# The one-hot of the nodes in a graph attention kernel: made on ScalarE in ten activations instead of one comparison on VectorE

## The chip, the cores and the metric

One core of a Trainium2 chip runs the whole program. The metric is the device time of one execution in microseconds (us), lower is better. GpSimd is called POOL in the rows, VectorE DVE, ScalarE ACT, TensorE PE (its weight loads PEld) and SyncE SP; a q behind the name (SPq) is the engine's queue.

## What is computed

One block of a graph transformer on 6250 nodes of 256 features, with 206,250 edges sorted by destination:

```
xn  = layernorm(x)
x   = x + GAT(xn, edges) + linear_attention(xn)
x   = x + MoE(layernorm(x))          # 2 of 8 experts, the same two for all tokens
```

The change touches the graph attention alone. Cut to what matters it is

```
h = (xn @ W.T).reshape(n, 8, 32)
enc = relu(edge_attr @ edge_W.T + edge_b)                      # 206250 x 256
alpha = leaky(a_src.h[src] + a_dst.h[dst] + sum(enc * h[dst], -1))
ex = exp(alpha - segment_max(alpha, dst)[dst])
out = segment_sum(ex * h[src], dst) / segment_sum(ex, dst)     # per head
```

The kernel brings `h[dst]` to the edges by a matmul with a one-hot matrix: the rows of the nodes of a piece of edges are in a window in SBUF, and the column of an edge in the one-hot has a 1 where its node stands. Making this one-hot matrix, `MT`, is the operation in question.

## The kernel before

**Stages.** A first stage normalises x and writes a table of node rows to HBM (`node_table`, 272 floats a node) and a table of the same rows cut into three bf16 parts (`window_table`). The linear attention follows. Then the edges are loaded as 110 rows of 1875 and turned into tables. Then comes the loop over the groups, from about 390 to 2930 us of the profiled execution, which is the part of the kernel that the change is in. The experts follow.

**The loop.** There are G = 110 groups of J = 15 tiles of T = 125 edges. A group has BN = 5 pieces of BT = 3 tiles (375 edges); the destinations of a piece lie in a window of WN = 42 nodes, and as the window has three bf16 parts, it takes WR = 126 partitions. A step works on three groups at once: gx, whose scores are computed, gy = gx - 1, whose softmax and messages are computed, and the group before it (`late`), whose last two pieces are summed. A step goes through u = 0 to 7, a pair of tiles each (the last has one). The order of the work on each engine is the order of the code; all waits are on semaphores.

For gx, in each u:
- TensorE (`tiles`, lines 971 to 983) computes the edge encoding into `encP` and, with `MT` as the stationary operand, the node rows into `hdP`. `encP` has one buffer of a pair: the next pair waits for ScalarE's encode (`f_relu`) and for VectorE's products (`f_prod`).
- ScalarE (`encode`, line 1205) takes the Relu of the encoding into `er`.
- VectorE (`product`, 1563, then `add_up`, 1569) multiplies the two and sums by head.

For gy, VectorE computes the scores at u = 0 (`scores`, 1577 and 1579, after the wait for the group's 15 gathers), running maxima over the edges at u = 0 to 2 (1600 to 1630, with small transposes on TensorE and copies on ScalarE between them: 1192, 1196, 1199), the shift at u = 3 (1635), and from u = 4 on the messages of one piece at a time (1643), the carry row at the end (1652). ScalarE computes the exponentials at u = 4 (1239 to 1242), then copies the indices of the next group to be gathered (1220), and from u = 3 on makes the one-hot of the edges by destination, `M`, one piece in each u (`onehot`: three Abs of 125x128 on lines 1211 to 1213, one Relu of 125x384 on 1215). TensorE sums the messages (`add_messages`, 1028, and 1031 for the carry row) and has matmuls whose result nobody reads (`keep_busy`, 988) ahead of its waits. ScalarE copies the sums out at u = 2 (1225).

**The gathers.** GpSimd issues 15 indirect DMAs a group (line 777), of 125 rows of `node_table` each, into `Gr`, which has two buffers. Piece by piece it waits for TensorE to have summed the same piece of the group two before (`f_agg`).

**The one-hot of the nodes.** `MT` (126 x 1875 bf16, two buffers) is made for group gx + 1 in step gx. SP loads `locB`, the place of every edge's node in its window, broadcast over 126 partitions (`load_places`, line 535, 461 KB a group), after the `MT` of the group two before is made. `iota_n` holds the window place of each partition. VectorE compares the two in one operation at u = 4 (`spread`, line 1555), behind the messages of piece 0. It waits for `locB` (`f_loc`) and for TensorE to have used the buffer (`f_hd`), and sets `f_MT`, on which TensorE waits at u = 0 of the next group and SP before the next load of places. The first group's is made ahead of the loop.

Of the kernel before, what the change touches and what calls it, by code (L numbers as in the profile page):

```python
# [10 lines left out]
ALU = mybir.AluOpType  # L11
ACT = mybir.ActivationFunctionType
# [5 lines left out]
T = 125  # L18
# [12 lines left out]
BT = 3  # L31
BN = J // BT
OWN = 3
U = (J + 1) // 2
# [6 lines left out]
WR = WN * NP  # L41
# [20 lines left out]
def gps_block(nc, x, src, dst, edge_attr_3, L0_gnn_W, L0_gnn_a_src, L0_gnn_a_dst, L0_gnn_edge_W,  # L62
# [11 lines left out]
    with ExitStack() as ctx:  # L74
# [5 lines left out]
        def sem(name):  # L80
            return ctx.enter_context(nc.semaphore(name))
# [32 lines left out]
        ones = sb("ones", [K, K])  # L114
# [65 lines left out]
        spread = later(T, [H, T], "p (h e) -> p h e", h=H)  # L180
# [194 lines left out]
        s_wv = sem("s_wv")  # L375
# [31 lines left out]
        f_copied = sem("f_copied")  # L407
        f_exp, f_expg = sem("f_exp"), sem("f_expg")
        f_fac, f_crow = sem("f_fac"), sem("f_crow")
        f_apart = sem("f_apart")  # L410
        f_v = sem("f_v")
        f_agg = sem("f_agg")
        f_P = sem("f_P")
# [716 lines left out]

        @block.scalar
        def _(ac):
            for s, credit in ((s_xnTs, 2), (s_hrow, 2), (s_yTr, 2), (s_hid, 4), (f_relu, 1), (f_P, 1)):
                ac.sem_inc(s, credit)
            ac.wait_ge(s_var, 1)
            ac.activation(rstd[:, :], rstd[:, :], ACT.Sqrt).then_inc(s_sd, 1)
# [50 lines left out]
            def in_groups():  # L1187
                sums, small = bank[6], bank[7]

                def breaks(gy):  # L1190
                    ac.wait_ge(f_w, w_done("bwd", gy))
                    ac.activation(any_new[:, 1:K + 1], small[0:1, 384:384 + K], ACT.Copy).then_inc(f_copied, 1)  # L1192

                def ends(gy):
                    ac.wait_ge(f_C2, gy + 1)
                    ac.activation(end_row.rearrange("p (h k) -> p h k", k=JR)[:, :, 1:JR],
                                  small[0:1, 128:128 + K].rearrange("p (h k) -> p h k", k=JR)[:, :, 0:J],
                                  ACT.Copy).then_inc(f_copied, 1)
                    ac.activation(head_row, small[0:1, 256:256 + K], ACT.Copy).then_inc(f_copied, 1)

                def encode(gx, u):
                    count = len(pair_of(u))
                    ac.wait_ge(f_enc, U * gx + u + 1 + 2 * U)
                    ac.wait_ge(f_prod, U * gx + u + 1)
                    ac.activation(er[:, u % 2, 0:count, :], encP[0:T, 0:count, 0:HD], ACT.Relu).then_inc(f_relu, 1)  # L1205

                def onehot(gx, px, b):

                    ac.wait_ge(f_agg, VN * gx + b + 1)
                    ac.sem_inc(s_passed, 1)  # L1210
                    for j in range(BT * b, BT * b + BT):
                        ac.activation(M[:, px, j, :], iota_w[:, :], ACT.Abs,  # L1212
                                      bias=col_loc[:, bass.ds(J * gx + j, 1)]).then_inc(f_apart, 1)
                    ac.wait_ge(f_apart, J * gx + BT * b + BT)
                    ac.activation(M[:, px, BT * b:BT * (b + 1), :], M[:, px, BT * b:BT * (b + 1), :], ACT.Relu,  # L1215
                                  bias=onescol[:, :], scale=-1.0).then_inc(f_M, 1)

                def next_sources(g, par):

                    ac.activation(src_g[:, par, :], col_src[:, bass.ds(J * g, J)], ACT.Copy).then_inc(f_src[par], 1)  # L1220

                def sums_out(g, par):
                    ac.wait_ge(f_agg, VN * g + 3 * VN)
                    ac.wait_ge(f_stored, g + 1)
                    ac.activation(Ps[:, par, :], sums[:, 0:HD], ACT.Copy).then_inc(f_P, 1)  # L1225

                def step(gx, px, kx, gy, py, ky, last=False, late=None):
                    for u in range(U):
                        if gx is not None and u:
                            encode(gx, u)  # L1230
                        if late is not None and u == 2:
                            sums_out(*late)
                        if gy is not None and u == 0:
                            breaks(gy)
                        if gy is not None and u == 1:
                            ends(gy)
                        if gy is not None and u == 4:
                            ac.wait_ge(f_w, w_done("clamp", gy))
                            ac.activation(c_fac[:, :], c_dif[:, :], ACT.Exp).then_inc(f_fac, 1)
                            ac.wait_ge(f_w, w_done("shift", gy))  # L1240
                            ac.activation(small[0:T, 128:128 + J * H], dsh[:, :], ACT.Exp).then_inc(f_exp, 1)  # L1241
                            ac.activation(Gr[:, py, :, 0:HD].rearrange("p j (h b) -> p j h b", h=H)[:, :, :, DH:HB],
                                          dsh[:, :].rearrange("p (j h) -> p j h", h=H).unsqueeze(3),
                                          ACT.Exp).then_inc(f_expg, 1)
                            if gx is not None and not last:
                                ac.wait_ge(f_G[py], 16 * J * ky + 16 * J)
                                next_sources(gy + 2, py)
                        if gx is not None and u >= U - BN:
                            onehot(gx, px, u - U + BN)
                    if gx is not None and not last:  # L1250
                        encode(gx + 1, 0)

                ac.wait_ge(f_colv, COLV)
                next_sources(0, 0)
                next_sources(1, 1)
                encode(0, 0)
                step(0, 0, 0, None, None, None)
                step(1, 1, 0, 0, 0, 0)
                step(2, 0, 1, 1, 1, 0, late=(0, 0))
                with ac.Fori(1, G // 2 - 1) as i:  # L1260
                    step(2 * i + 1, 1, i, 2 * i, 0, i, late=(2 * i - 1, 1))
                    step(2 * i + 2, 0, i + 1, 2 * i + 1, 1, i, late=(2 * i, 0))
                step(G - 1, 1, G // 2 - 1, G - 2, 0, G // 2 - 1, last=True, late=(G - 3, 1))
                step(None, None, None, G - 1, 1, G // 2 - 1, late=(G - 2, 0))
                step(None, None, None, None, None, None, late=(G - 1, 1))
# [63 lines left out]
        @block.vector  # L1329
        def _(ve):  # L1330
            ve.memset(kmax[:, :], LOW).then_inc(s_kmax, 2)
            for s, credit in ((s_mixed, 2), (s_x1, 2), (s_z, 4), (g_done, 1), (s_wv, 8), (f_prod, 2), (f_red, 2), (f_MT, 2), (f_w, len(MAX_STEPS))):
                ve.sem_inc(s, credit)

            def part_stats(part, n):
# [213 lines left out]
            def in_groups():  # L1549
                small = bank[7]  # L1550

                def spread(gx, px, kx):
                    ve.wait_ge(f_loc[px], 16 * kx + 16)
                    ve.wait_ge(f_hd, U * gx + U)
                    ve.tensor_scalar(MT[:, px, :, :].rearrange("p j e -> p (j e)"), locB[:, px, :], iota_n[:, :], None,
                                     ALU.is_equal).then_inc(f_MT, 1)

                def product(gx, u):
                    count = len(pair_of(u))
                    ve.wait_ge(f_relu, U * gx + u + 2)  # L1560
# [97 lines left out]
                def step(gx, px, kx, gy, py, ky, last=False):  # L1658
                    for u in range(U):
                        if gx is not None:  # L1660
                            product(gx, u)
                        if gy is not None and u == 0:
                            scores(gy, py, ky)
                            before_scores(gy, py, ky)
                            running_maxima(gy, py)
                        if gx is not None and u:
                            add_up(gx, px, u - 1)
                        if gy is not None and u == 1:
                            maxima_over_tiles(gy)
                        if gy is not None and u == 2:  # L1670
                            node_maxima(gy, py)
                        if gy is not None and u == 3:
                            shift(gy)
                        if gy is not None and u >= 4:
                            messages(gy, py, u - 4)
                        if gx is not None and u == 4 and not last:
                            spread(gx + 1, 1 - px, kx + px)
                    if gx is not None:
                        add_up(gx, px, U - 1)
                    if gy is not None:  # L1680
                        messages(gy, py, VN - 1)
                        carried(gy)
# [2 lines left out]
                    ve.wait_ge(f_part[n], 16)  # L1685
                ve.memset(alL[:, :, :], 0.0).then_inc(f_begin, 1)
                ve.wait_ge(f_begin, START)
                ve.wait_ge(s_near, 1)
                ve.wait_ge(f_natd, NAT_STEPS + 2)
                spread(0, 0, 0)  # L1690
                step(0, 0, 0, None, None, None)
                with ve.Fori(0, G // 2 - 1) as i:
                    step(2 * i + 1, 1, i, 2 * i, 0, i)
# [238 lines left out]
```

## Time and profile before

| | us |
|---|---|
| time, median of 3 runs | 3453.57 (3450.79 to 3460.13) |
| the profiled execution, its own time | 3449.88 |
| its span, first to last instruction | 3448.1 |
| PE busy | 2808.5 (81%) |
| DVE busy | 2659.3 (77%) |
| POOL busy | 2102.9 (61%) |
| ACT busy | 1743.9 (51%) |

The mean granted clock of TensorE was 0.909 of full speed, which is 2.4 GHz; the other level is 1.2 GHz. Busy shares are of the whole span; the loop over the groups takes some 2540 us of it. In the rows a time is in us from the first instruction, a duration in us unless marked ns, and what stands in square brackets is how long the engine was idle before the operation and what ended it.

### The profile page before, as it was taken

To read this page: it belongs to the slowest core of one execution; us is meant where nothing else is said; L and a number is where in the kernel's file an instruction comes from. 1 tells how busy PE (TensorE), PEld (TensorE's weight loads), DVE (VectorE), ACT (ScalarE), POOL (GpSimd) and SP (SyncE) were. 2 spreads that over 40 slices of the span, in tenths; PEclk is the share of its full clock that TensorE was granted. 3 is DMA by queue.
4 is the path that set the end of the run, shared out by engine and by line. 5 is a ranking of instruction groups with operands and counts; after the bars stand their busy time and mean duration, and the time that the engine had idled before them with its cause. 6 is when DMAs were issued, how large, how long until landed. Compare 5 with 4: busy or idle time off the path is not lost.

```text
span 3448.1 us, 64307 instructions
## 1 busy us (share of the span) xinstructions
PE 2808.5 (81%) x12128; PEld 1772.2 (51%) x12128; DVE 2659.3 (77%) x5850; ACT 1743.9 (51%) x4487; POOL 2102.9 (61%) x1786
## 2 busy tenths in 40 slices
PE   3786388888888888888888888888888888279998
PEld 2574144544444444444444454444444445278887
DVE  6846588888889888888888888888888888634445
ACT  1322465555556555555556555555655555034443
POOL 1101578887888787888887888888888886300000
PEclk9968599999999999999999899999999989569999
DMA  5351455555555555555555555555555553300000
GB/s 128 117 146 48 123 140 135 136 137 136 133 137 139 136 137 135 137 137 135 136 136 138 131 139 135 138 132 138 137 137 132 137 136 96 81 25 18 18 18 21
DMA packets 388395, 400.76 MB, mean 116 GB/s; under 512 B 189978, under 2 KB 321637, under 8 KB 387929
## 3 DMA queue, kind: packets, MB, share of 16 engines
q0 software_dynamic: 211200, 226.32, 27.2%
q1 hardware_dynamic: 177169, 174.16, 18.9%
q14 instruction: 18, 0.15, 0.0%
q8 instruction: 8, 0.13, 0.0%
HBM read 348.04 MB, written 50.44 MB: 116 GB/s over the span
## 4 chain that ended last, share of the span: by engine, by line
PE 34%; DVE 22%; issue 17%; POOL 11%; DMA 7%; ACT 5%; DVEq 1%; SPq 1%; ACTq 0%; POOLq 0%
POOL shared L777 11%; PE bank L1028 9%; DMA shared<-node_table,src_g 5%; DVE early L1569 4%; DVE shared L1643 3%; PE encP L978 3%; PE bank L988 3%; DVE early L1563 3%; ACT early L1205 3%; PE hdP L1117 2%; PE bank L1117 2%; PE encP L1106 2%; PE hdP L1106 2%; PE bank L1031 2%; PE encP L920 1%
## 5 line engine op out<-in xcount | busy, mean ns | idle before, releaser
L777 POOL DMA_INDIRECT shared<-node_table,src_g x1650 | 2029.0, 1230 | 533.4 <-issue 474.5
L1028 PE MATMUL bank<-shared 125*128 125x264 f32 x3300 | 912.4, 417 | 92.9 <-DVE shared L1643 89.6
L1563 DVE TENSOR_TENSOR early<-early,hdP 125x528 f32<-125x528 f32 x880 | 585.6, 665 | 269.1 <-ACT early L1205 267.8
L1205 ACT ACTIVATE early<-encP 125x528 f32<-125x528 f32 x880 | 507.6, 577 | 539.1 <-PE encP L978 537.2
L1028 PEld LDWEIGHTS bank<-shared 125*128 125x128 f32 x3300 | 619.2, 201 | 311.8 <-DVE shared L1643 210.6
L1569 DVE TENSOR_REDUCE early<-early 125x16 f32<-125x528 f32 x880 | 581.1, 660 | 0.0
L1212 ACT ACTIVATE shared<-iota_w,xnT 125x128 f32<-125x128 f32 x1650 | 534.8, 389 | 0.0
L1643 DVE TENSOR_TENSOR shared<-shared,bank 125x768 f32<-125x768 f32 x550 | 518.8, 944 | 0.3 <-ACT bank L1241 0.3
L978 PE MATMUL encP<-WencP,xnT 21*125 21x264 bf16 x1650 | 381.1, 307 | 149.8 <-ACT early L1205 97.6
L988 PE MATMUL bank<-identb 128*128 128x512 bf16 x1650 | 460.8, 414 | 0.4 <-ACT early L1225 0.4
L982 PE MATMUL hdP<-xnT,MT_mem 126*125 126x264 bf16 x1650 | 391.7, 315 | 0.0
L1215 ACT ACTIVATE shared<-shared,onescol 125x384 f32<-125x384 f32 x550 | 338.3, 615 | 17.9
L978 PEld LDWEIGHTS encP<-WencP,xnT 21*125 21x125 bf16 x1650 | 173.2, 136 | 336.4 <-ACT early L1205 157.3
L1192 ACT ACTIVATE xnT<-bank 1x128 f32<-1x128 f32 x110 | 29.4, 268 | 522.4 <-DVE early L1601 522.4
L988 PEld LDWEIGHTS bank<-identb 128*128 128x128 bf16 x1650 | 170.6, 103 | 161.1 <-issue 36.0
L982 PEld LDWEIGHTS hdP<-xnT,MT_mem 126*125 126x125 bf16 x1650 | 167.6, 140 | 162.2 <-issue 148.7
L1106 PE MATMUL encP<-xnT,shared 128*128 (+1 forms) x400 | 96.6, 384 | 20.2 <-ACT shared L1315 10.1
L998 PE MATMUL bank<-ident,early 125*128 125x125 f32 x110 | 36.2, 329 | 88.5 <-DVE early L1579 88.5
L1106 PEld LDWEIGHTS encP<-xnT,shared 128*128 128x128 f32 x400 | 74.8, 192 | 37.9 <-ACT shared L1315 19.1
L741 POOL COPY xnT<-xnTs 128x250 f32 x50 | 19.9, 398 | 121.7 <-ACT xnTs L1142 121.7
L1106 PE MATMUL hdP<-xnT,shared 128*128 (+1 forms) x400 | 92.5, 373 | 0.0
L1117 PE MATMUL hdP<-shared 128*125 128x256 f32 x416 | 91.9, 379 | 0.0
(300 smaller groups left out, 3101.3 us busy)
## 6 DMA issues: line engine op xcount, KB each, us to landing
xnT<-loc_table SPq DMA_DIRECT2D x110, 461.4 KB
xnT<-window_table SPq DMA_DIRECT2D x550, 65.0 KB
shared<-node_table,src_g POOLq DMA_INDIRECT x1650
state_table<-early SPq DMA_DIRECT2D x110, 132.0 KB, 4.9
window_table<-early SPq DMA_DIRECT2D x50, 173.2 KB
early<-break_table SPq DMA_DIRECT2D x110, 62.5 KB
state_table<-MT_mem SPq DMA_DIRECT2D x1, 6188.0 KB
node_table<-early SPq DMA_DIRECT2D x50, 119.0 KB
```

The costliest lines, as they stand in the source:

```text
L777: po.indirect_dma_start(out=Gr[:, par, j, :], out_offset=None, in_=node_table, in_offset=bass.IndirectOffsetOnAxis(ap=src_g[:, par, j:j + ...
L978: mm = pe.matmul(encP[0:T, n, 0:HD], eaTg[0:ER, px, j * T:(j + 1) * T], WencP[0:ER, :], start=True, stop=True)
L982: mm = pe.matmul(hdP[0:T, 2 * (u % 2) + n, 0:HD], MT[:, px, j, :], win[:, px, j // BT, :], start=True, stop=True)
L988: pe.matmul(unread[:, :], identb[:, :], identb[:, :].unsqueeze(1).broadcast_to([K, 4, K]), start=True, stop=True)
L1028: mm = pe.matmul(sums[:, 0:HD], M[:, py, j, :], Gr[:, py, j, 0:HD], start=(j == 0), stop=False)
L1106: mm = pe.matmul(bank[j % 4][:, 0:CH], W1[:, n, k, f * K:(f + 1) * K], xnT[:, k:k + 1, bass.ds(c * CH, CH)].rearrange("p a e -> p (a e)"), ...
L1205: ac.activation(er[:, u % 2, 0:count, :], encP[0:T, 0:count, 0:HD], ACT.Relu).then_inc(f_relu, 1)
L1212: ac.activation(M[:, px, j, :], iota_w[:, :], ACT.Abs, bias=col_loc[:, bass.ds(J * gx + j, 1)]).then_inc(f_apart, 1)
L1215: ac.activation(M[:, px, BT * b:BT * (b + 1), :], M[:, px, BT * b:BT * (b + 1), :], ACT.Relu, bias=onescol[:, :], scale=-1.0).then_inc(f_M, 1)
L1563: ve.tensor_tensor(pr[:, u % 2, 0:count, :], er[:, u % 2, 0:count, :], hdP[0:T, 2 * (u % 2):2 * (u % 2) + count, 0:HD], ALU.mult).then_inc ...
L1569: ve.tensor_reduce(al[:, px, 2 * u:2 * u + count, :], pr[:, u % 2, 0:count, :].rearrange("p n (h b) -> p n h b", h=H), AX.X, ALU.add).then ...
L1643: ve.tensor_tensor(rows[:, :, :, 0:DH], rows[:, :, :, 0:DH], weights.rearrange("p (j h) -> p j h", h=H).unsqueeze(3) .broadcast_to([T, VT, ...
```

## The change

The comparison leaves VectorE's order. ScalarE makes `MT` in five pieces of 375 columns, by |iota_n - locB| and then Relu(1 - that), which is 1 where the two are equal and 0 elsewhere, as they are whole numbers. The pieces for group gx + 1 stand at the end of u = 1 to 5 of step gx, behind the copies (u = 1, 2) and behind the one-hot of the edges (u = 3 to 5). The second operation waits for the first (`f_off`), and the last of the ten sets `f_MT`. For the first group all five pieces are made ahead of the loop. The steps of the last group make none.

```diff
         @block.scalar
...
+                def spread(gx, px, kx, b):
+
+                    if b == 0:
+                        ac.wait_ge(f_loc[px], 16 * kx + 16)
+                        ac.wait_ge(f_hd, U * gx + U)
+                    piece = MT[:, px, BT * b:BT * (b + 1), :].rearrange("p j e -> p (j e)")
+                    ac.activation(piece, locB[:, px, BT * b * T:BT * (b + 1) * T], ACT.Abs, bias=iota_n[:, :],
+                                  scale=-1.0).then_inc(f_off, 1)
+                    ac.wait_ge(f_off, BN * gx + b + 1)
+                    done = ac.activation(piece, piece, ACT.Relu, bias=ones[0:WR, 0:1], scale=-1.0)
+                    if b == BN - 1:
+                        done.then_inc(f_MT, 1)
...
                         if gx is not None and u >= U - BN:
                             onehot(gx, px, u - U + BN)
+                        if gx is not None and u and not last and u <= BN:
+                            spread(gx + 1, 1 - px, kx + px, u - 1)
                     if gx is not None and not last:
                         encode(gx + 1, 0)
...
+                ac.wait_ge(s_near, 1)
+                for b in range(BN):
+                    spread(0, 0, 0, b)
                 encode(0, 0)
...
         @block.vector
...
-                def spread(gx, px, kx):
-                    ve.wait_ge(f_loc[px], 16 * kx + 16)
-                    ve.wait_ge(f_hd, U * gx + U)
-                    ve.tensor_scalar(MT[:, px, :, :].rearrange("p j e -> p (j e)"), locB[:, px, :], iota_n[:, :], None,
-                                     ALU.is_equal).then_inc(f_MT, 1)
...
                         if gy is not None and u >= 4:
                             messages(gy, py, u - 4)
-                        if gx is not None and u == 4 and not last:
-                            spread(gx + 1, 1 - px, kx + px)
...
-                ve.wait_ge(s_near, 1)
                 ve.wait_ge(f_natd, NAT_STEPS + 2)
-                spread(0, 0, 0)
```

## Rows read from the trace of the kernel before

**Rows 1.** Stages: stretch, its length, busy us of each engine (instructions), PEclk, DMA.

```profile
390.00:2890.00 2500.00, 2136.20 (x9084) 1214.37 (x9084) 2141.99 (x4439) 1447.70 (x3913) 1999.22 (x1627) 0.93 0.55 136
```

**Rows 2.** Groups by line, GpSimd: count, busy us, mean ns, idle before, releasers.

```profile
L777 POOL DMA_INDIRECT shared<-node_table,src_g x1650 | 2029.0, 1230 | 533.4 <-issue 474.5 <-PE bank L1028 28.1 <-ACT src_g L1220 16.1
```

**Rows 3.** Timeline of GpSimd: start, us, operation, idle before it.

```profile
1615.20 1.21 POOL L777 DMA_INDIRECT shared<-node_table,src_g  x1 [0.30 <-issue]
1616.71 1.46 POOL L777 DMA_INDIRECT shared<-node_table,src_g  x1 [0.30 <-issue]
```

**Rows 4.** Timeline of VectorE, the carry row of two steps, 107 steps apart.

```profile
432.59 0.47 DVE L1652 SCALAR_TENSOR_TENSOR crow<-c_raw,straddle,c_fac 1x264 f32<-1x264 f32 x1
...
2893.02 0.47 DVE L1652 SCALAR_TENSOR_TENSOR crow<-c_raw,straddle,c_fac 1x264 f32<-1x264 f32 x1
```

**Rows 5.** Timeline of VectorE in one step.

```profile
1603.51 0.69 DVE L1563 TENSOR_TENSOR early<-early,hdP 125x528 f32<-125x528 f32 x1
...
1614.30 0.70 DVE L1563 TENSOR_TENSOR early<-early,hdP 125x528 f32<-125x528 f32 x1 [0.17 <-ACT early L1205]
...
1616.39 0.71 DVE L1555 TENSOR_SCALAR MT_mem<-xnT,iota_n 126x1875 bf16<-126x1875 bf16 x1
1617.01 0.70 DVE L1563 TENSOR_TENSOR early<-early,hdP 125x528 f32<-125x528 f32 x1
...
1621.79 0.43 DVE L1563 TENSOR_TENSOR early<-early,hdP 125x264 f32<-125x264 f32 x1 [0.19 <-ACT early L1205]
...
1625.21 0.68 DVE L1563 TENSOR_TENSOR early<-early,hdP 125x528 f32<-125x528 f32 x1
```

**Rows 6.** Timeline of VectorE, the scores of another step.

```profile
1578.76 0.36 DVE L1577 TENSOR_TENSOR early<-early,shared 125x120 f32<-125x120 f32 x1 [0.90 <-DMA shared<-node_table,src_g]
```

**Rows 7.** Three single steps in the view of stages, from carry row to carry row.

```profile
1188.50:1210.10 21.60, 18.44 (x86) 10.56 (x85) 19.58 (x43) 13.35 (x36) 17.33 (x15) 1.00 0.55 137
1532.80:1555.00 22.20, 19.86 (x86) 11.35 (x85) 19.84 (x42) 13.23 (x36) 17.94 (x15) 0.92 0.58 140
1576.80:1603.10 26.30, 23.81 (x86) 13.29 (x85) 19.82 (x42) 13.16 (x36) 20.82 (x19) 0.74 0.52 132
```

**Rows 8.** Groups by line and shape, ScalarE.

```profile
L1212 ACT ACTIVATE shared<-iota_w,xnT 125x128 f32<-125x128 f32 x1650 | 534.8, 389 | 0.0
...
L1215 ACT ACTIVATE shared<-shared,onescol 125x384 f32<-125x384 f32 x550 | 338.3, 615 | 17.9
```

**Rows 9.** Timeline of ScalarE in the step of rows 5.

```profile
1607.01 0.25 ACT L1199 ACTIVATE xnT<-bank 1x128 f32<-1x128 f32 x1
...
1609.20 0.61 ACT L1205 ACTIVATE early<-encP 125x528 f32<-125x528 f32 x1 [1.94 <-PE encP L978]
1609.71 0.39 ACT L1225 ACTIVATE early<-bank 128x264 f32<-128x264 f32 x1
1610.41 0.61 ACT L1205 ACTIVATE early<-encP 125x528 f32<-125x528 f32 x1 [0.32 <-PE encP L978]
...
1613.50 0.61 ACT L1205 ACTIVATE early<-encP 125x528 f32<-125x528 f32 x1 [0.96 <-PE encP L978]
...
1614.67 0.97 ACT L1212 ACTIVATE shared<-iota_w,xnT 125x128 f32<-125x128 f32 x3
1615.67 0.62 ACT L1215 ACTIVATE shared<-shared,onescol 125x384 f32<-125x384 f32 x1
1616.19 0.59 ACT L1205 ACTIVATE early<-encP 125x528 f32<-125x528 f32 x1
...
1621.21 0.39 ACT L1205 ACTIVATE early<-encP 125x264 f32<-125x264 f32 x1 [0.46 <-PE encP L978]
```

**Rows 10.** Timelines of VectorE and TensorE at the start of the loop.

```profile
388.83 0.71 DVE L1555 TENSOR_SCALAR MT_mem<-xnT,iota_n 126x1875 bf16<-126x1875 bf16 x1 [5.76 <-DMA xnT<-loc_table]
...
394.52 0.67 PE L978 MATMUL encP<-WencP,xnT 21*125 21x264 bf16 x2 [51.62 <-DMA xnT<-window_table]
```

**Rows 11.** Timeline of SP, the load of the places.

```profile
1613.39 0.34 SPq L535 DMA_DIRECT2D xnT<-loc_table  x1
```

More of the change, by code:

```diff
@@ L409, in gps_block @@
         f_fac, f_crow = sem("f_fac"), sem("f_crow")
-        f_apart = sem("f_apart")
+        f_apart, f_off = sem("f_apart"), sem("f_off")
         f_v = sem("f_v")
@@ L1132, in _ @@
         def _(ac):
-            for s, credit in ((s_xnTs, 2), (s_hrow, 2), (s_yTr, 2), (s_hid, 4), (f_relu, 1), (f_P, 1)):
+            for s, credit in ((s_xnTs, 2), (s_hrow, 2), (s_yTr, 2), (s_hid, 4), (f_relu, 1), (f_P, 1), (f_MT, 2)):
                 ac.sem_inc(s, credit)
@@ L1331, in _ @@
             ve.memset(kmax[:, :], LOW).then_inc(s_kmax, 2)
-            for s, credit in ((s_mixed, 2), (s_x1, 2), (s_z, 4), (g_done, 1), (s_wv, 8), (f_prod, 2), (f_red, 2), (f_MT, 2), (f_w, len(MAX_STEPS))):
+            for s, credit in ((s_mixed, 2), (s_x1, 2), (s_z, 4), (g_done, 1), (s_wv, 8), (f_prod, 2), (f_red, 2), (f_w, len(MAX_STEPS))):
                 ve.sem_inc(s, credit)
```

## Prediction

> **What bounds the kernel now.** I read the engine totals first, then the group of the gathers, the timelines of GpSimd, VectorE and ScalarE over one step, and at last the lengths of the steps beside the granted clock. In the loop over the 110 groups no engine of the four is idle for long by the table of stages: TensorE 85%, VectorE 86%, GpSimd 80%, ScalarE 58% busy [rows 1]. GpSimd's 80% is in truth all of its time: the 1650 gathers are 1230 ns each and nearly all of the idle time before them is "issue", not a wait for anybody [rows 2]. One gather starts 1.51 us after the last (1615.20 to 1616.71) [rows 3], so 15 gathers take 22.7 us, plus what lengthens single ones. The mean step is (2893.02 - 432.59) / 107 = 23.0 us [rows 4], with 108 of these rows from the first to the last. That is the gathers' pace.
>
> The three other engines form a ring inside the step, and alone it would be quicker. In the step shown, VectorE's first product starts at 1603.51 and the next step's at 1625.21, which is 21.70 us [rows 5]. So the ring has 23.0 - 21.7 = 1.3 us a step to spare. It gives that back by waiting for a gather, as the 0.90 us at the scores in another step [rows 6], after which TensorE's clock falls and the step takes 26.3 us [rows 7]. The question is whether the ring, with ScalarE's new work in it, stays under 22.7.
>
> **What goes.** VectorE loses one comparison a step: it starts at 1616.39 and the next product at 1617.01, so 0.62 us of queue time [rows 5]. With it goes a delay of GpSimd: the gather that runs beside the comparison takes 1.46 us instead of 1.21 [rows 3]. By the means of rows 2 the gathers hold (1230 - 1210) x 1650 = about 33 us above the 1.21 us of an undelayed one, and most of that I put down to the 110 comparisons.
>
> The page "SBUF — State Buffer" of the Trainium skill (SBUF: two separate sides) says why: a VectorE operation in a two-port mode locks GpSimd out of the port that it writes gather descriptors through. By that rule, the trace agrees (1.46 us beside 1.21), and the first rival below is the case in which only this counts.
>
> **What comes.** Ten ScalarE operations a step on 126x375. The nearest row is the Relu on 125x384, 615 ns; the 128-wide one takes 389 ns [rows 8], so 375 columns are about 0.61 us, bf16 or not (the trace shows no bf16 case of this size; bounds are taken below). A dependent operation starts 0.03 us after the end of the one before (1614.67 + 0.97 to 1615.67), and an independent one 0.52 us after such a Relu's start (1615.67 to 1616.19) [rows 9]. One piece is Abs 0.61 + 0.03 + Relu 0.52 = 1.16 us, five are 5.8 us a step. In the step at full clock ScalarE goes from 13.35 us busy [rows 7] to some 19, still under 23. Its total is not the limit; its order is.
>
> **The step laid out again.** Times are those of rows 5 and 9. A product starts 0.80 us after its encode on ScalarE (1613.50 to 1614.30), for the short last pair 0.58 (1621.21 to 1621.79).
> - Piece 0 comes after the copies of u=1 (1607.01 + 0.25), into 1.94 us in which ScalarE waits: free.
> - Piece 1 comes after the copy at 1609.71 + 0.39 = 1610.10 and ends at 1611.26. Encode 3 slips from 1610.41 to there (+0.85). VectorE's product 3 is later still, so nothing moves yet.
> - Encode 3 takes 0.51, its one-hot of the edges 1.52 (1614.67 to 1616.19), piece 2 1.16. Encode 4 is at 1614.45 instead of 1613.50, where it had waited 0.96 for TensorE. Product 4 is at 1615.25 (+0.95), and with it VectorE is behind.
> - From encode 4 to the one-hot are 1.17 us with the exponentials (1613.50 to 1614.67), then 1.52 and piece 3, 1.16. Encode 5: 1618.30, before 1616.19 (+2.11). Product 5: 1619.10.
> - Encode 6: 0.51 + 1.52 + 1.16 later, 1621.49. Product 6: 1622.29. There is no piece after it, so encode 7 is at 1623.52.
> - VectorE now needs product, sum and messages, 2.09 us (1614.30 to 1616.39), from product 6: product 7 at 1624.38, before 1621.79. The comparison's 0.62 us are spent waiting for ScalarE.
> - Product 7 to the next step's product 0 is unchanged, 1625.21 - 1621.79 = 3.42 us, and encode 0 of the next group (1623.52 + 0.28 + 1.52 = 1625.32) is in time. The next step starts at 1627.80: a step of 24.3 us, 2.6 longer.
>
> At 24.3 us a step the ring is slower than the gathers (22.7), so GpSimd begins to wait for buffers and the 33 us it gains are worth nothing. I saw no other engine that gains time: TensorE's keep-busy matmuls stay and it gets about 2.5 us more idle in the second half of each step.
>
> **TensorE's clock.** A step at 2.4 GHz throughout (granted 1.00) took 21.6 us, one with 0.92 took 22.2, one with 0.74 took 26.3, of which 0.90 was the wait for a gather [rows 6, 7]. So a short fall to 1.2 GHz costs about 0.6 us and a long one 26.3 - 21.7 - 0.9 = 3.7 us. The long one came after TensorE had stood idle with VectorE through those 0.90 us. After the change it idles more in every step, but for the most part beside ScalarE's work, where slower matmuls are covered. I take the price of the short fall, 0.6 us a step.
>
> **The sum.** 24.3 + 0.6 = 24.9 us instead of 23.0, over 107 steps: +203 us. At the start the five pieces of the first group (5.8 us from 388.83) take the place of one comparison and end at 394.6, where TensorE's first matmul starts at 394.52 after waiting for its windows [rows 10]: +0.1. The first, short step has no scores to hide five pieces under; I add 3 us. The buffer of indices for piece 0 is asked for at 1613.39 [rows 11] and is wanted at 1607.26 + 21.7 = 1629, 15 us later; the first one of the loop held VectorE up by 5.76 us only [rows 10], so no wait. 3449.9 (the profiled execution: span 3448.1 and 1.8 around it) + 206 = 3656 us. The median of the runs shown is 3453.6, 0.1% above the profiled one.
>
> **Bounds of the unknown term.** If a bf16 piece took what 128 columns take (0.39 + 0.03 + about 0.30 = 0.72 us), the walk, in which four pieces lie on the path, gives 24.3 - 4 x 0.44 = 22.5 us a step, just under the gathers. If it took 0.70 + 0.03 + 0.61 = 1.34, it gives 25.0, with the clock 25.6, 3731 us. I stay with 0.61 because 384 columns are nine away and 128 are 247 away. The page "ScalarE: Activation LUTs" (What ACT_TABLE_LOAD costs) of the skill gives 280 ns + 0.833 ns a column with a bias pointer, an estimate of 592 ns for 375; the walk by it would be within 0.1 us a step of mine.
>
> **Rivals.**
> - The ring hides it, and the gathers stay the bound and lose their delay. It decides at a step under 22.7 us, so at pieces of (24.3 - 22.7) / 4 less, 0.76 us. Then 3450 - 30 = 3420 us, faster. For it: ScalarE waits in every step (0.96, 0.46 us and more), GpSimd is the pace today. Against: the long waits lie at encodes 2 and 4 (1.94 and 0.96), while pieces 2 to 4 stand in the dense half. Chance 0.08; 0.04 more that it ends at the gathers' pace with some steps longer, no change within 0.3% (10 us, about what can be told from none).
> - The clock falls for long in each step. TensorE's idle time in the second half is in many pieces but adds up to more than before. Price 3.7 us in place of 0.6: 28.0 us a step, +535, 3988 us; if in one step of two, 24.3 + 2.15 = 26.45 a step, 3822 us. For it: 0.9 us of waiting was enough in rows 6 and 7. Against: those 0.9 us were one stretch with nothing queued, and a slow stretch keeps TensorE busy and so raises the clock again. Chance 0.13.
> - The change doesn't do what it says, because piece 0 waits for its indices and blocks the encodes behind it: if they landed 5 us late in every step it would be 5 less the 1.94 us of idle, 28 us a step, some 3985 us. Chance 0.02.
>
> **How the numbers follow.** Forecast 0.73: steps of 24.2 to 25.7 us, 3580 to 3740. The likeliest's own range is that. The given range reaches up to a long fall in two steps of five (24.3 + 1.85 = 26.15, 3790) and down to a piece of 1.0 us with half the price of the clock (23.65 + 0.3 = 23.95, 3550). Slower by over 0.3%: 0.88; within: 0.04; faster: 0.08.
>
> **What would show it.** The rows of the carry on VectorE should stand 24 to 25 us apart. ScalarE should have 550 Abs and 550 Relu on 126x375 at 0.6 us; VectorE's wait for ScalarE before its products should grow by some 3 us a step, and lie at products 4 to 7; the gathers should all take 1.21 us and wait for TensorE's sums, over 1 us a step; the wait for gathers at the scores should vanish. Steps of 23.0 would show the ring hid it; pieces off 1.16 us the sizing; a clock below 0.85 the second rival.

## The result and the profile after

The changed kernel takes 3559.57 us (median of 4 runs, 3558.38 to 3563.1), the kernel before 3452.53. The ratio is 1.0305, with a 95% interval of 1.0289 to 1.0322: 107 us slower. The forecast was slower, at 3656 with a range of 3550 to 3790. The sign and the order of work on ScalarE came out as forecast; the term for TensorE's clock did not, and the size was near half of what was forecast. At 3560 the time lies near the lower end of the given range, and outside the 3580 to 3740 of the likeliest case.

The groups by line of the changed kernel (busy us, mean ns, idle before and its releasers); the first is the page's row for all engines:

```profile
PE 2817.4 (79%) x12128; PEld 1782.4 (50%) x12128; DVE 2597.6 (73%) x5740; ACT 2302.0 (65%) x5587; POOL 2084.2 (59%) x1786
...
L777 POOL DMA_INDIRECT shared<-node_table,src_g x1650 | 2010.1, 1218 | 659.9 <-issue 472.2
...
L1575 DVE TENSOR_TENSOR early<-early,hdP 125x528 f32<-125x528 f32 x880 | 586.6, 667 | 507.7 <-ACT early L1205 507.2
...
L1227 ACT ACTIVATE MT_mem<-MT_mem,ones 126x375 bf16<-126x375 bf16 x550 | 334.8, 609 | 18.0
...
L1224 ACT ACTIVATE MT_mem<-xnT,iota_n 126x375 bf16<-126x375 bf16 x550 | 328.0, 596 | 15.5 <-issue 14.8
```

The gathers (line 777) still have a mean of 1.2 us, but now they are idle for 127 us more than in [rows 2]. VectorE's products (line 1575 now) wait 507 us for ScalarE's encodes. The new operations take 596 and 609 ns, where 610 had been put down.

The step is read from the carry rows on VectorE:

```profile
440.54 0.47 DVE L1664 SCALAR_TENSOR_TENSOR crow<-c_raw,straddle,c_fac 1x264 f32<-1x264 f32 x1
...
3004.51 0.47 DVE L1664 SCALAR_TENSOR_TENSOR crow<-c_raw,straddle,c_fac 1x264 f32<-1x264 f32 x1
```

That is (3004.51 - 440.54) / 107 = 23.96 us a step, against 22.99 in [rows 4]. (There are 110 such rows in either kernel; the steps behind these, with less work in them, are left out in both.) The profiled executions differ by 3563.1 - 3449.9 = 113 us. 107 steps of 0.97 us are 104 of them, the start of the loop is 8 (440.54 - 432.59), and what comes behind the last of these rows is 2.

One step of the changed kernel, ScalarE, with the rows that answer to [rows 9]:

```profile
1617.88 0.27 ACT L1192 ACTIVATE xnT<-bank 1x128 f32<-1x128 f32 x1 [4.45 <-DVE early L1613]
...
1618.94 0.59 ACT L1224 ACTIVATE MT_mem<-xnT,iota_n 126x375 bf16<-126x375 bf16 x1
...
1620.95 0.61 ACT L1205 ACTIVATE early<-encP 125x528 f32<-125x528 f32 x1 [0.77 <-PE encP L978]
...
1621.73 0.61 ACT L1224 ACTIVATE MT_mem<-xnT,iota_n 126x375 bf16<-126x375 bf16 x1
...
1622.89 0.59 ACT L1205 ACTIVATE early<-encP 125x528 f32<-125x528 f32 x1
...
1626.04 0.59 ACT L1205 ACTIVATE early<-encP 125x528 f32<-125x528 f32 x1
...
1628.64 0.59 ACT L1224 ACTIVATE MT_mem<-xnT,iota_n 126x375 bf16<-126x375 bf16 x1
1629.27 0.61 ACT L1227 ACTIVATE MT_mem<-MT_mem,ones 126x375 bf16<-126x375 bf16 x1
1629.78 0.59 ACT L1205 ACTIVATE early<-encP 125x528 f32<-125x528 f32 x1
...
1632.94 0.59 ACT L1205 ACTIVATE early<-encP 125x528 f32<-125x528 f32 x1
...
1634.96 0.37 ACT L1205 ACTIVATE early<-encP 125x264 f32<-125x264 f32 x1
```

Encodes 3 to 7 have no bracket at all: ScalarE never waits from 1621.73 on, where in the kernel before it had waited before encodes 3, 4 and 7 [rows 9] and 0.31 us before encode 6. But ahead of line 1192 it stands idle for 4.45 us, and it does so in each step: 488 us in 110 of them.

VectorE in the same step, answering to [rows 5]:

```profile
1615.32 0.68 DVE L1575 TENSOR_TENSOR early<-early,hdP 125x528 f32<-125x528 f32 x1
...
1626.82 0.70 DVE L1575 TENSOR_TENSOR early<-early,hdP 125x528 f32<-125x528 f32 x1 [0.95 <-ACT early L1205]
...
1630.56 0.70 DVE L1575 TENSOR_TENSOR early<-early,hdP 125x528 f32<-125x528 f32 x1 [1.56 <-ACT early L1205]
...
1633.72 0.70 DVE L1575 TENSOR_TENSOR early<-early,hdP 125x528 f32<-125x528 f32 x1 [0.98 <-ACT early L1205]
...
1635.82 0.42 DVE L1575 TENSOR_TENSOR early<-early,hdP 125x264 f32<-125x264 f32 x1
...
1639.23 0.68 DVE L1575 TENSOR_TENSOR early<-early,hdP 125x528 f32<-125x528 f32 x1
```

Products 4, 5 and 6 wait 3.5 us together. And GpSimd, which had hardly waited for anybody in [rows 2], now waits once in nearly every step, beyond the usual 0.30:

```profile
1632.33 1.21 POOL L777 DMA_INDIRECT shared<-node_table,src_g  x1 [1.38 <-PE bank L1028]
```

So the gathers set the pace no longer; the ring of the other three does.

### The profile page after: what moved, and what is told of

It reads as the page before. It is cut to its first block, busy times and chain, and to the rows that moved or that the text cites. A ratio compares the mean times of both kernels' runs of the same rounds, so it can differ in the third digit from the quotient of the medians.

```text
span 3561.3 us, 65615 instructions
## 1 busy us (share of the span) xinstructions
PE 2817.4 (79%) x12128; PEld 1782.4 (50%) x12128; DVE 2597.6 (73%) x5740; ACT 2302.0 (65%) x5587; POOL 2084.2 (59%) x1786
## 3 DMA queue, kind: packets, MB, share of 16 engines
q0 software_dynamic: 211200, 226.32, 24.8%
## 4 chain that ended last, share of the span: by engine, by line
ACT 27%; PE 23%; issue 22%; DVE 20%; ACTq 4%; DVEq 1%; DMA 1%; POOL 1%; SPq 1%; POOLq 0%
ACT shared L1212 11%; ACT MT_mem L1224 7%; PE bank L1028 5%; ACT early L1205 3%; DVE shared L1655 3%; DVE early L1575 3%; DVE early L1581 3%; PE hdP L1117 2%; PE bank L1117 2%; PE bank L1031 2%; PE encP L1106 2%; ACTq L1212 1%; PE hdP L1106 1%; DVE crow L1664 1%; PE encP L920 1%
## 5 line engine op out<-in xcount | busy, mean ns | idle before, releaser
L1028 PE MATMUL bank<-shared 125*128 125x264 f32 x3300 | 925.2, 420 | 130.3 <-DVE shared L1655 128.6
L1028 PEld LDWEIGHTS bank<-shared 125*128 125x128 f32 x3300 | 632.6, 205 | 359.7 <-DVE shared L1655 255.2
L978 PE MATMUL encP<-WencP,xnT 21*125 21x264 bf16 x1650 | 373.1, 301 | 260.3 <-ACT early L1205 207.5
L1205 ACT ACTIVATE early<-encP 125x528 f32<-125x528 f32 x880 | 499.6, 568 | 93.3 <-PE encP L978 93.3
L988 PE MATMUL bank<-identb 128*128 128x512 bf16 x1650 | 478.2, 426 | 0.4 <-ACT early L1238 0.4
L1227 ACT ACTIVATE MT_mem<-MT_mem,ones 126x375 bf16<-126x375 bf16 x550 | 334.8, 609 | 18.0
L1224 ACT ACTIVATE MT_mem<-xnT,iota_n 126x375 bf16<-126x375 bf16 x550 | 328.0, 596 | 15.5 <-issue 14.8
```

Source lines behind the costliest of these rows:

```text
L978: mm = pe.matmul(encP[0:T, n, 0:HD], eaTg[0:ER, px, j * T:(j + 1) * T], WencP[0:ER, :], start=True, stop=True)
L988: pe.matmul(unread[:, :], identb[:, :], identb[:, :].unsqueeze(1).broadcast_to([K, 4, K]), start=True, stop=True)
L1028: mm = pe.matmul(sums[:, 0:HD], M[:, py, j, :], Gr[:, py, j, 0:HD], start=(j == 0), stop=False)
L1224: ac.activation(piece, locB[:, px, BT * b * T:BT * (b + 1) * T], ACT.Abs, bias=iota_n[:, :], scale=-1.0).then_inc(f_off, 1)
```

## The experiments

Two theories stood at the start. Theory A: the order decides; the pieces cost because they stand between the encodes of the dense second half. Theory B: ScalarE's added work of 5.8 us a step costs, wherever it stands.

**Three pieces in the idle time ahead of the running maxima.** The edit, on the changed kernel:

```diff
+PLACES = {0: (0, 1, 2), 1: (3,), 2: (4,)}
...
+                        if gx is not None and u == 0 and not last:
+                            for b in PLACES.get(0, ()):
+                                spread(gx + 1, 1 - px, kx + px, b)
                         if gy is not None and u == 0:
                             breaks(gy)
...
-                        if gx is not None and u and not last and u <= BN:
-                            spread(gx + 1, 1 - px, kx + px, u - 1)
+                        if gx is not None and u and not last:
+                            for b in PLACES.get(u, ()):
+                                spread(gx + 1, 1 - px, kx + px, b)
```

> The changed kernel with the ten operations at other places: pieces 0 to 2 at u = 0, ahead of ScalarE's wait for the running maxima (4.45 us of idle time in the trace), piece 3 at u = 1, piece 4 at u = 2. Theory A, the order decides: three pieces are 3.5 us and fit into the 4.45, the others end before VectorE or TensorE is ready for what follows, so no piece lies on the path. The ring is under 22.7 us again, the gathers set the step at 15 x 1.517 = 22.75, and they have lost their delay beside the comparison: about 3425 us, 1% faster than the kernel before. Theory B, ScalarE's 5.8 us more work a step cost by their amount: 3560 us, as the change.

Measured: 3433.15 us, 0.9951 of the kernel before (0.9935 to 0.9968). The same ten operations, at other places, are 126 us faster than in the change and faster than the kernel before. Its step is 22.76 us, from the carry rows (2871.13 - 435.55) / 107, where 22.75 had been expected; the total is 8 us above the 3425. Theory B is out. The idle time that the pieces went into was there in the kernel before, as the step of [rows 9] shows. Here is ScalarE in that step, and then in one step of the new kernel:

```profile
1606.09 0.27 ACT L1192 ACTIVATE xnT<-bank 1x128 f32<-1x128 f32 x1 [4.46 <-DVE early L1601]
```

```profile
1615.00 0.60 ACT L1225 ACTIVATE MT_mem<-xnT,iota_n 126x375 bf16<-126x375 bf16 x1
1615.63 0.61 ACT L1228 ACTIVATE MT_mem<-MT_mem,ones 126x375 bf16<-126x375 bf16 x1
...
1617.91 0.61 ACT L1228 ACTIVATE MT_mem<-MT_mem,ones 126x375 bf16<-126x375 bf16 x1
1620.54 0.27 ACT L1193 ACTIVATE xnT<-bank 1x128 f32<-1x128 f32 x1 [2.02 <-DVE early L1618]
```

The three pieces run from 1615.00 to 1618.52, and the engine still waits 2.02 us behind them. The mean wait there is 1.34 us a step.

**One u earlier and one u later.** `PLACES = {0: (0,), 1: (1,), 2: (2,), 3: (3,), 4: (4,)}` and `{2: (0,), 3: (1,), 4: (2,), 5: (3,), 6: (4,)}`.

> The five pieces one u earlier, at u = 0 to 4 (piece 0 ahead of the wait at u = 0). Theory A: only three pieces stand behind encodes 2 to 4 and encode 6 no longer waits for one; product 7 comes some 1.1 us earlier, the step is 22.75 to 22.9 instead of 23.9, about 3430 to 3445 us. Theory B: 3560.

> The five pieces one u later, at u = 2 to 6. Theory A: piece 4 now stands ahead of encode 7, which slips by 1.16 us, and product 7 by about 0.9; nothing is won at u = 1, where the piece was free. Steps of 24.8, about 3655 us. Theory B: 3560.

Measured: 3546.31 us (1.0281, 1.0260 to 1.0301) and 3689.83 us (1.0697, 1.0675 to 1.0718). The direction is theory A's both times. The sizes missed, the first by over 100 us: I had forecast 3430 to 3445. TensorE and ScalarE in a step of the first in which the clock fell, both rows with their releaser:

```profile
1623.03 2.96 PE L1029 MATMUL bank<-shared 125*128 125x264 f32 x6 [0.70 <-DVE shared L1660]
...
1626.74 0.61 ACT L1206 ACTIVATE early<-encP 125x528 f32<-125x528 f32 x1 [0.87 <-PE encP L979]
```

With no piece ahead of encode 6 ScalarE is ready for it, and now waits for TensorE: its six sums had to wait for VectorE's messages, and those stand behind product 4, which the piece at u = 3 had made late. At that point the clock had fallen, so they took 2.96 us. In the 18 of 107 steps without a stretch at 1.2 GHz the same happens one pair later: the sums wait 1.41 us for the messages of the next piece, and ScalarE waits before encode 7, as in this one:

```profile
1699.14 1.60 PE L1029 MATMUL bank<-shared 125*128 125x264 f32 x6 [1.41 <-DVE shared L1660]
...
1701.03 0.39 ACT L1206 ACTIVATE early<-encP 125x264 f32<-125x264 f32 x1 [0.78 <-PE encP L979]
```

Product 5 waits 1.56 us for its encode here too, as in the changed kernel, since a piece still stands ahead of encode 5. Taking one piece off the path uncovered the next late thing, 0.5 us behind it (steps without a stretch at 1.2 GHz were 23.4 us, against 23.9), and the steps with one were 23.9, so the fall took back most of that. In the later placement the steps without such a stretch were 24.8 us, as forecast, and the others 25.3; the mean was 25.16. The forecast had no term for the clock. In these others VectorE waits 0.51 us a step for TensorE in the running maxima at the start of the step, against 0.05 in the steps without.

**Two pieces ahead, one at each of u = 1 to 3.** `PLACES = {0: (0, 1), 1: (2,), 2: (3,), 3: (4,)}`.

> Pieces 0 and 1 at u = 0, 2 at u = 1, 3 at u = 2, 4 at u = 3; none at u = 4, where one u earlier still had one. In the trace of that run TensorE's six sums behind the first messages were the late ones for encode 6 (ScalarE waited 0.87 us for them), and they were late because product 5, at 15.3 us of the step, sent VectorE nothing sooner. Theory A with TensorE in it: without the piece at u = 4 encode 5 comes at 13.3 us of the step instead of 14.5, the messages, TensorE's sums and encode 6 follow, product 7 at 18.6, the ring is 22.0 and the gathers set the step at 22.76: 3433 us, as with three pieces at u = 0. Rival: each piece left in the second half costs its 1.1 us in proportion, the single one at u = 3 too: 23.2 us a step, 3480.

Measured: 3453.83 us against 3449.31, a ratio of 1.0013 (1.0004 to 1.0023): no faster than the kernel before, and 20 us slower than with three pieces ahead. The step is (2896.11 - 436.95) / 107 = 22.98. Neither expectation held: steps at full clock were 22.3, not 22.0, which is still under the gathers' pace, but only 40 of the 107 were at full clock, and the others took 23.4. Three single steps of this kernel in the view of stages (length, busy us of PE, PEld, DVE, ACT, POOL, then PEclk):

```profile
1587.75:1609.99 22.24, 18.50 (x86) 10.61 (x85) 18.94 (x41) 18.32 (x47) 17.67 (x16) 1.00 0.56 140
1609.99:1633.25 23.26, 20.03 (x86) 11.34 (x85) 19.09 (x42) 18.76 (x47) 18.38 (x16) 0.93 0.55 136
1539.54:1563.65 24.11, 21.15 (x86) 12.29 (x85) 19.39 (x41) 18.77 (x47) 18.97 (x16) 0.86 0.55 131
```

In these three a clock of 0.93 costs 1.0 us of a step and one of 0.86 costs 1.9; over all steps it is 0.7 (46 steps, mean 23.05) and 1.8 (21 steps, 24.11). In the second of the three ScalarE waits for TensorE before encode 6 (1.33 us), as it did with the pieces one u earlier. Here the fall is paid for.

**The removal alone.** The kernel before, with the comparison taken out of the loop:

```diff
-                    ve.wait_ge(f_hd, U * gx + U)
+                    ve.wait_ge(f_hd, U * 0 + U)
...
-                        if gx is not None and u == 4 and not last:
-                            spread(gx + 1, 1 - px, kx + px)
+                        if gx is not None and u == 4 and not last and not (isinstance(gx, int) and gx == 0):
+                            ve.wait_ge(f_loc[1 - px], 16 * (kx + px) + 16)
+                            ve.sem_inc(f_MT, 1)
...
                 spread(0, 0, 0)
+                spread(1, 1, 0)
```

> The kernel before, without the comparison inside the loop: the one-hots of the first two groups are made ahead of it and used for all groups (this part of the computation is left out). It shows what the removal alone is worth. Theory: the gathers are the pace and lose the delay of 0.25 us a step that a comparison gives them; their mean falls from 1.230 to 1.212 us, the step from 23.0 to 22.75, about 3423 us. Rival: the delay beside the comparison is chance and the gathers go on at 23.0: 3450. Rival: VectorE's 0.62 us count too: 22.4 a step, 3385.

Measured: 3429.06 us, 0.9941 (0.9924 to 0.9957), steps of 22.74 us. The theory holds and both rivals are out: VectorE's 0.62 us are worth nothing beyond the gathers' delay, and that delay is worth some 21 us. The gathers' row:

```profile
L777 POOL DMA_INDIRECT shared<-node_table,src_g x1650 | 2003.6, 1214 | 535.6 <-issue 474.9 <-PE bank L1028 35.2 <-ACT src_g L1220 13.4
```

**The comparison added back to the changed kernel.**

```diff
                         if gy is not None and u >= 4:
                             messages(gy, py, u - 4)
+                        if gx is not None and u == 4 and not last:
+                            ve.wait_ge(f_loc[1 - px], 16 * (kx + px) + 16)
+                            ve.tensor_scalar(spare_MT[:, :], locB[:, 1 - px, :], iota_n[:, :], None,
+                                             ALU.is_equal)
```

> The changed kernel with VectorE's comparison added back at its old place, written to a tile that nobody reads. Theory: VectorE waits 1.57 us for ScalarE just behind that place, so the 0.62 us are free and the step stays 23.95: 3560 us; the gathers' mean goes back from 1.218 to about 1.23, and that too is hidden, as they wait for TensorE by 1.1 us a step. Rival: the 0.62 us that left VectorE were a gain inside the result: 24.6 a step, 3626.

Measured: 3560.11 us (1.0309, 1.0292 to 1.0326), the change's own time. VectorE and GpSimd in a step of it:

```profile
1625.27 0.71 DVE L1691 TENSOR_SCALAR xnT<-xnT,iota_n 126x1875 bf16<-126x1875 bf16 x1
...
1626.92 0.70 DVE L1576 TENSOR_TENSOR early<-early,hdP 125x528 f32<-125x528 f32 x1 [0.93 <-ACT early L1206]
...
1625.28 1.21 POOL L778 DMA_INDIRECT shared<-node_table,src_g  x1 [0.30 <-issue]
```

The wait of 1.56 before product 5 is now 0.93: the 0.62 us are taken from it, and in the changed kernel they were worth nothing. The other half of the expectation missed: the gather beside the comparison took 1.21, and the mean stayed at 1.218 (more on that at the end).

**More and fewer unread matmuls.** `keep_busy(sums, 4)` ahead of the first messages became 10, and was left out.

> The changed kernel with ten instead of four unread matmuls ahead of the first messages of a group, where TensorE stands idle. Theory: the fall of the clock to 1.2 GHz in the second half of most steps is rarer, and as it was free the step stays 23.9 to 24.0, 3555 to 3565 us. Rival: the fall costs the 0.6 us that the prediction gave it and the ring without it is shorter: steps near 23.4, 3500.

> The changed kernel without those four matmuls. The clock is at 1.2 GHz for longer in the second half. Theory: that is covered by ScalarE as long as it ends in that half: 23.9 to 24.2 us a step, 3555 to 3590. Rival, each fall costs as in the kernel before (0.6 a short one, 3.7 a long one): 24.5 to 27, 3620 or more.

Measured: 3598.08 us (1.0418, 1.0397 to 1.0438) with ten and 3565.56 us (1.0323, 1.0303 to 1.0344) with none. The same 1000 us of the loop, from 1000 to 2000, first in the changed kernel, then without the four:

```profile
1000.00:2000.00 1000.00, 821.64 (x3499) 470.07 (x3499) 799.28 (x1667) 766.66 (x1921) 761.98 (x626) 0.94 0.50 131
```

```profile
1000.00:2000.00 1000.00, 828.56 (x3329) 483.56 (x3328) 787.39 (x1664) 770.98 (x1923) 763.26 (x626) 0.87 0.52 131
```

The clock goes from 0.94 to 0.87, so TensorE is at 1.2 GHz for twice as long, and the kernel loses 6 us at most, 0.05 us a step (the two intervals overlap). The fall is covered, as the theory said. With ten the theory failed. The extra matmuls did not hold the clock (106 of the 107 steps now had a stretch at 1.2 GHz, against 86), and on the slow clock they were too much, as TensorE's rows of one step say:

```profile
1617.75 4.47 PE L988 MATMUL bank<-identb 128*128 128x512 bf16 x10
1622.02 2.11 PE L1028 MATMUL bank<-shared 125*128 125x264 f32 x6
```

ScalarE then waited 1.63 us for TensorE before encode 6. That is one of 13 steps like it, of 25.7 us; the others took 24.1. The run says nothing on what the fall costs in the changed kernel, since it put TensorE on the path.

**One piece of the whole group ahead of the wait.** Two operations of 1875 columns at u = 0, the first group's on VectorE:

```diff
-                def spread(gx, px, kx, b):
+                def spread(gx, px, kx):
...
+                    ac.activation(whole, locB[:, px, :], ACT.Abs, bias=iota_n[:, :], scale=-1.0).then_inc(f_off, 1)
+                    ac.wait_ge(f_off, gx)
+                    ac.activation(whole, whole, ACT.Relu, bias=ones[0:WR, 0:1], scale=-1.0).then_inc(f_MT, 1)
...
+                        if gx is not None and u == 0 and not last:
+                            spread(gx + 1, 1 - px, kx + px)
                         if gy is not None and u == 0:
                             breaks(gy)
```

> One Abs and one Relu over the whole group (1875 columns) at u = 0 ahead of the wait, and the first group's one-hot made on VectorE as before. From 0.88 ns a column and about 0.28 us for each operation, the two take some 3.8 us of the 4.45 of idle time. Theory A: the gathers set the step at 22.75, the start of the loop is as before: about 3420 us, a little better than with pieces. Theory B: fewer fixed costs, 3.8 us instead of 5.8, still slower than before, some 3520. If it spills over the idle time by x, the step grows by x over the ring's length only from 22.7 on.

Measured: 3432.84 us, 0.9943 (0.9926 to 0.9959): as with pieces, no better. ScalarE:

```profile
1616.31 1.85 ACT L1222 ACTIVATE MT_mem<-xnT,iota_n 126x1875 bf16<-126x1875 bf16 x1
1618.19 1.86 ACT L1224 ACTIVATE MT_mem<-MT_mem,ones 126x1875 bf16<-126x1875 bf16 x1
1621.86 0.27 ACT L1192 ACTIVATE xnT<-bank 1x128 f32<-1x128 f32 x1 [1.81 <-DVE early L1606]
```

The two take 3.74 us, as worked out, and fit. Steps are 22.80 us, where 22.75 had been expected, and the total is 13 us above the expected 3420. The gathers are the pace again, so the 2 us of fixed cost saved are worth nothing, and making the first group's one-hot on VectorE won nothing that the runs show. This kernel and the one with three pieces ahead beat both kernels, by 0.5%, and both are some 4 us from the removal alone.

## Why the prediction was right in sign and too high

**The bound before: right.** The gathers set the pace at 15 x 1.515 and the ring, in a step at full clock, had 1.3 us to spare. The removal alone gives 22.74 us a step and 3429 us, where the first rival's price was 3420.

**What goes: right.** The 0.62 us of VectorE were covered (the comparison added back cost nothing), and what the gathers gained was worth nothing once the ring was the slower one.

**The size of the operations: right.** 596 and 609 ns where 610 was taken.

**The walk through the step: right in its order, 0.36 us long.** Measured from product 0, encode 3 is at 7.57 us (walk 7.75), encode 5 at 14.46 (14.79), encode 7 at 19.64 (20.01), the next step at 23.91 (24.29). The spacings were read in [rows 9] where ScalarE had come out of a wait: encode to the next operation 0.51, encode 4 to its one-hot 1.17. Where it doesn't wait they are 0.49 and 1.08 (1626.04 to 1627.12 in the trace). Piece 1 starts 0.27 us after the copy ahead of it, where the walk had the copy's whole 0.39. These small spacings add up to the difference, which is worth 0.36 x 107 = 39 us.

**The clock: the step that failed.** "I take the price of the short fall, 0.6 us a step" was the term, and it measured 0.02. From the carry rows and the granted clock, 21 of the 107 steps had no stretch at 1.2 GHz and a mean of 23.94 us; 84 had one short stretch (clock 0.93) and 23.95. The last two had a longer one (0.86) and took 24.52 and 24.60, with a wait of ScalarE for TensorE before encode 7, so the cover is not without end. One step in two halves, split behind encode 4:

```profile
1614.91:1626.60 11.69, 9.23 (x45) 4.78 (x43) 9.91 (x27) 7.81 (x19) 9.35 (x8) 1.00 0.46 114
1626.60:1638.83 12.23, 10.79 (x41) 6.63 (x42) 9.46 (x15) 10.55 (x29) 8.92 (x8) 0.86 0.52 147
```

The fall lies in the second half, where ScalarE is busy for 10.55 of 12.23 us and VectorE's products wait for it. The prediction had said just that ("slower matmuls are covered") and then charged a price that was read in steps of the kernel before, where TensorE was on the path. The price itself was well read: in that kernel 63 steps at full clock took 21.96 us and 20 steps at 0.92 or 0.93 took 22.59, and ScalarE's mean wait for TensorE before encode 6 went from 0.31 to 1.22 us with the fall. In the changed kernel that wait is 0 in both kinds of step. The price that was taken less the one measured is 0.58 x 107 = 62 us, the larger part of the miss. The second rival, a long fall in each step, did not come: the clock over the loop was 0.94 in both kernels, carry row to carry row. Nor did the third: ScalarE waited for the places once, for 0.8 us. That next to nothing is charged for a fall is true of this order of the work only: with two pieces ahead a step at 0.93 cost 0.7 us more than one at 1.00.

**The start: 8 us, not 3.** Steps 0 and 1 were denser too, which I had put at 3 us, and the first gather started 0.9 us later in this execution (376.19 against 375.31), which is not of the change.

The terms give 203 - 39 - 62 = 102 us for the steps, where 104 were measured. That the time fell into the given range owes something to luck: its lower end had been made for a shorter piece and half the price of the clock, and what brought the time down there was no shorter piece and no price at all.

**What would show it.** The gathers did wait for TensorE's sums, 1.1 us over the usual a step, though their mean was 1.218 us and not 1.21, the wait at the scores is gone, and the clock is not under 0.85 over the loop. VectorE's wait for ScalarE before its products went from 268 us to 507, 2.2 us a step, not 3, and lies at products 4 to 6; product 7 has none, as VectorE itself is the late one there; the walk had that, though the signs in the prediction named product 7.

## What to carry to other kernels

Before work is moved to an engine with free time, find the place in its order where it is idle and look at what waits behind it. The same ten operations cost 107 us between the encodes and won 17 to 21 when most of them stood in an idle stretch of 4.45 us that the profile of before had shown as ScalarE's wait for the running maxima. A price that was read in steps where an engine was on the path, like that of the clock, holds only where it is on the path again.

The page "ScalarE: Activation LUTs" of the Trainium skill (Rules for kernel authors) says to use VectorE rather than ScalarE for work like Relu, being up to about 3 times faster in bf16. By engine time the trace agrees: 0.71 us for one comparison on VectorE against 1.86 us for one activation of the same 1875 columns, and it takes two of these. By the time of the kernel it was the other way round once the two were well placed, since the comparison stood in the way of the gathers.

## What the runs showed of the hardware

What a comparison and a gather cost each other depends on how the two lie. In the kernel before, 132 gathers ran beside one of the 110 comparisons, and 79 of them took longer than 1.25 us, by 28.5 us in all. In 51 of these cases the comparison had begun before the gather and ended 0.2 to 0.6 us into it, and the gather ended 1.08 us after the comparison. In the other 28 the comparison began 0.2 to 0.5 us into the gather, and the gather ended 0.34 us after it.

In 16 other cases it was the comparison that took longer, 0.8 to 1.1 us instead of 0.71, while both gathers beside it took their usual time:

```profile
445.16 1.21 POOL L777 DMA_INDIRECT shared<-node_table,src_g  x1 [0.30 <-issue]
445.73 1.08 DVE L1555 TENSOR_SCALAR MT_mem<-xnT,iota_n 126x1875 bf16<-126x1875 bf16 x1
446.67 1.22 POOL L777 DMA_INDIRECT shared<-node_table,src_g  x1 [0.30 <-issue]
```

It began over 0.5 us into one gather and ended some 0.15 us into the next. In the 15 comparisons that are left neither was longer; nearly all of these began within 0.06 us before and 0.15 us after a gather's start. With the comparison added back to the changed kernel the same three cases occur in other shares: 4 gathers were longer, by 0.8 us in all, 77 of the 109 comparisons were (0.95 us in the middle), and in 28, the step shown among them, neither. That is why the gathers' mean did not rise there; the time went to VectorE, which had it to spare.

The page "SBUF — State Buffer" of the Trainium skill (SBUF: two separate sides) describes a lock that the one which starts first, VectorE's two-port operation or GpSimd's, holds for its whole instruction while the other is blocked. The traces agree that one of the two is held up, now the gather and now the comparison, and by less than the other's whole length. They differ in two ways, and decide it here: a gather that had begun first was still held up by a comparison that began 0.2 to 0.5 us into it, and where both began together neither was held up. So an overlap alone is not a price. Which part of a gather needs the port was not tried by itself.

An activation in place on 126x375 bf16 took 609 ns and one of 125x384 f32 took 615, so the type made no difference; one of 1875 columns took 1859, which is 0.83 us for each 1000 columns above the first 375.
